# Masks of three attentions added in 32 by 32 pieces from turned copies, with new orders of all engines

### What does this kernel compute?

```python
# A0: self attention, causal mask and key mask
scores = jnp.einsum('bhqd,bhkd->bhqk', Q, K) / jnp.sqrt(jnp.float32(D_K))
scores = jnp.where(causal[None, None] & q_pad_mask, scores, -jnp.inf)
attn = jax.nn.softmax(scores, axis=-1)
x = _layer_norm(x + _merge_heads(attn @ V) @ wo, g1, b1)
...
# A2: cross attention, one mask of queries by keys for each batch
scores = jnp.where(mask[:, None, :, :] == 0, jnp.float32(NEG), scores)
...
# A5: self attention, one mask of queries by keys for all batches
scores = jnp.where(mask[None, None], -jnp.inf, scores)
```

### What does the change do?

The mask products of A0, A2 and A5 are no longer four of 128 by 128 by 512, but sixteen of 32 by 32 by 512 (`turned_masks`), for both orders of the scores. Bank j is filled by four pieces g = 0 to 3: piece g reads mask rows and identity from partition group (g + j) mod 4 and writes partition group g. For this the masks are held in four copies, turned by 32 partitions each, and also transposed. Those of A2 and A5 are turned and transposed on the host, so their loads are eight times as large; the causal mask is turned by 32 small VectorE copies at the start. In the second order A0 adds only the causal mask this way, and its key mask becomes a bias of the exponential. The raw pair masks lie in the space of the weights of F1, whose load waits until they are read. One pair mask is made on GpSimd. All engines' lists are new; below is their first part.

```diff
 TENSOR = """
-0.warm.begin.12:0 0.xT.A0.0:0 0.xT.A0.1:1 0.Q.A0.0:2 1.xT.A0.0:3 1.xT.A0.1:4 0.Q.A0.1:5 1.Q.A0.0:6 1.K.A0:7 1.Q.A0.1:0
-1.M.A0:1342 1.S.A0 0.K.A0:6 1.V.A0:7 0.V.A0:0 1.mT.A0 1.MT.A0 0.M.A0:7506 1.ST.A0 0.S.A0 1.K.A1:2 1.V.A1:4 1.PV.A0.2
-1.PV.A0.0 1.PV.A0.3 1.PV.A0.1 0.mT.A0 0.MT.A0 1.oT.A0.1:3 1.oT.A0.0:1 0.ST.A0 1.nT.A0.0:2 1.nT.A0.1:4 1.O.A0.0:3
...
+0.warm.begin.12:0 0.xT.A0.1:0 0.xT.A0.0:1 0.Q.A0.1:2 1.xT.A0.0:3 1.xT.A0.1:4 0.Q.A0.0:5 1.K.A0:6 1.Q.A0.0:7 1.Q.A0.1:0
+1.M.A0:1342 1.S.A0 1.V.A0:6 0.K.A0:7 0.V.A0:0 1.mT.A0 1.MT.A0 0.M.A0:6570 0.S.A0 1.ST.A0 1.PV.A0.0 1.PV.A0.1 0.mT.A0
+0.MT.A0 1.PV.A0.2 1.PV.A0.3 1.oT.A0.0:4 0.ST.A0 1.oT.A0.1:2 1.nT.A0.0:1 1.K.A1:3 1.nT.A0.1:4 0.PV.A0.0 1.O.A0.0:2
...
 VECTOR = """
-1.x_t.A0.0 0.q_t.A0.0 0.keys.all 1.mask.self 1.k_eo.A0 1.q_t.A0.1 1.max.A0.0 1.max.A0.1 1.max.A0.2 1.max.A0.3 0.v.A0
...
+0.x_t.A0.0 1.x_t.A0.0 0.keys.all 1.mask.self 1.q_t.A0.0 1.q_t.A0.1 0.mask.self 1.max.A0.1 1.max.A0.2 1.max.A0.3
...
+        pair_raw = [weights["F1"][:, 1024 * x:1024 * x + 1024].bitcast(I32) for x in range(B)]
+        pair_turned = per_batch("pair_turned", [128, 2, GROUPS, N], BF16)
...
+        def turned(x, s, keys_first):
+            if s == "A0":
+                return causal_t_turned if keys_first else self_turned[x]
+            return (pair_turned[x] if s == "A2" else sxs_turned)[:, int(keys_first), :, :]
...
                 load_stage(sp, "A5")
+                for x in range(B):
+                    sp.wait_ge(*made(x, "mask", "pair"))
                 load_stage(sp, "F1")
...
+                nc.gpsimd.affine_select(out=causal_t[:], in_=causal_t[:], compare_op=ALU.is_ge, fill=MASKED, base=0,
+                                        pattern=[[1, 128]], channel_multiplier=-1).then_inc(made_causal, 1)
...
+                def turned_masks(x, s, keys_first, groups):
+                    for j in groups:
+                        for g in range(4):
+                            rows_in, rows_out = group_rows((g + j) % 4), group_rows(g)
+                            mm = nc.tensor.matmul(by_head(scores(x, s, j)[rows_out, :]), id16[rows_in, rows_in],
+                                                  turned(x, s, keys_first)[rows_in, j, :].unsqueeze(1).broadcast_to([32, GH, N]),
+                                                  start=True, stop=False, skip_group_check=True)
+                    return mm
...
-                            mm = nc.tensor.matmul(dst, id16[:], mask_rows(x, s).unsqueeze(1).broadcast_to([128, GH, N]),
-                                                  start=True, stop=False, skip_group_check=True)
...
-                def masks_t(x, s, groups):
-                    for j in groups:
-                        mm = nc.tensor.matmul(by_head(scores(x, s, j)[:]), mask_rows(x, s), id16[:].unsqueeze(1).broadcast_to([128, GH, N]),
-                                              start=True, stop=False, skip_group_check=True)
...
-                        if s == "A1":
+                        if s in ("A0", "A1"):
                             act.wait_ge(keys_made, 2)
                             nc.scalar.activation(dst, scores(x, s, j)[:], ACT.Exp, bias=key_col[:, x:x + 1]).then_inc(done["act", "exp"], 1)
...
+                dve.wait_ge(made_causal, 2)
+                for turned_of, src in ((causal_turned, causal), (causal_t_turned, causal_t)):
+                    for j in range(GROUPS):
+                        for g in range(4):
+                            ins = nc.vector.tensor_copy(turned_of[group_rows((g + j) % 4), j, :], src[group_rows(g), :])
+                    ins.then_inc(turned_made, 1)
```

More of the change, by code:

```diff
@@ L45 @@
[L45 to L54, removed]
@@ new lines @@
+0.V.A2:2 1.K.A2:5 1.mT.A1 0.Q.A1.1:6 0.Q.A1.0:1 1.ST.A1 0.M.A1:1256 0.S.A1 0.V.A1:0 1.PV.A1.0 1.PV.A1.1 1.PV.A1.2
+1.PV.A1.3 1.oT.A1.0:7 0.mT.A1 1.K.A3:0 1.nT.A1.0:4 1.oT.A1.1:3 0.ST.A1 1.nT.A1.1:7 1.O.A1.0:4 1.O.A1.1 0.V.A3:3
+0.PV.A1.2 0.PV.A1.3 0.PV.A1.0 0.PV.A1.1 0.oT.A1.1:7 0.oT.A1.0:5 1.xT.F0.1:6 0.nT.A1.0:4 1.xT.F0.0:2 0.nT.A1.1:0
+0.O.A1.0:1 1.H.F0.0:5 0.O.A1.1 1.H.F0.1:7 1.Y.F0.0:4 0.xT.F0.0:6 0.xT.F0.1:2 1.Y.F0.1 0.H.F0.0:0 0.H.F0.1:1 0.Y.F0.0:5
+1.xT.A2.0:7 1.xT.A2.1:6 0.Y.F0.1 1.Q.A2.1:2 1.Q.A2.0:4 1.K.A4:0 1.M.A2:1765 1.S.A2 0.xT.A2.0:2 1.V.A4:4 0.xT.A2.1:0
@@ new lines @@
+0.K.A4:3 0.Q.A2.0:2 0.Q.A2.1:0 1.mT.A2 1.MT.A2 0.M.A2:4203 0.S.A2 1.ST.A2 1.R.A2:6 1.PV.A2.2 0.mT.A2 1.PV.A2.3
+1.PV.A2.0 1.PV.A2.1 0.MT.A2 1.oT.A2.1:5 1.oT.A2.0:7 0.ST.A2 1.nT.A2.0:1 1.nT.A2.1:7 0.R.A2:5 1.O.A2.0 1.O.A2.1
+0.PV.A2.0 0.PV.A2.1 0.PV.A2.2 0.PV.A2.3 0.oT.A2.0:1 0.oT.A2.1:0 0.K.A3:7 0.nT.A2.0:3 0.nT.A2.1:4 1.xT.A3.0:2
+1.xT.A3.1:1 0.O.A2.0 0.O.A2.1 1.Q.A3.0:0 1.Q.A3.1:6 1.M.A3:3421 1.S.A3 0.xT.A3.1:0 0.xT.A3.0:6 1.V.A3:7 0.Q.A3.1:5
+0.Q.A3.0:0 0.M.A3:6750 0.S.A3 1.wT.A3.2 1.wT.A3.0 1.wT.A3.1 1.wT.A3.3 1.PV.A3.0 1.PV.A3.1 1.PV.A3.2 1.PV.A3.3
@@ new lines @@
+1.oT.A3.0:2 1.oT.A3.1:1 0.wT.A3.1 1.nT.A3.0:3 1.nT.A3.1:4 1.O.A3.0:2 1.O.A3.1 0.wT.A3.0 0.wT.A3.2 0.wT.A3.3 0.PV.A3.0
+0.PV.A3.1 0.PV.A3.2 0.PV.A3.3 0.oT.A3.0:1 0.oT.A3.1:3 0.nT.A3.0:4 0.nT.A3.1:2 0.O.A3.0:5 1.xT.A4.1:0 0.O.A3.1
+1.xT.A4.0:6 1.Q.A4.1:7 1.Q.A4.0:1 1.S.A4:3420 0.V.A4:5 0.xT.A4.0:6 0.xT.A4.1:7 0.Q.A4.0:1 0.Q.A4.1:6 1.mT.A4
+0.S.A4:7516 1.ST.A4 1.PV.A4.0 1.PV.A4.1 0.mT.A4 1.PV.A4.2 1.PV.A4.3 1.oT.A4.0:2 1.R.A4:0 1.oT.A4.1:3 1.nT.A4.0:4
+0.ST.A4 1.nT.A4.1:2 1.O.A4.0 1.O.A4.1 0.PV.A4.0 0.PV.A4.1 0.PV.A4.2 0.PV.A4.3 0.R.A4:3 0.oT.A4.0:4 0.oT.A4.1:2
@@ new lines @@
+1.xT.A5.1:1 1.xT.A5.0:6 0.nT.A4.0:7 1.K.A5:5 0.nT.A4.1:4 0.O.A4.0 1.Q.A5.0:1 0.O.A4.1 1.Q.A5.1:6 1.M.A5:7245 1.S.A5
+0.xT.A5.0:1 0.xT.A5.1:6 1.V.A5:0 0.Q.A5.1:3 0.K.A5:6 0.Q.A5.0:1 1.mT.A5 1.MT.A5 0.M.A5:0316 0.S.A5 1.ST.A5 1.PV.A5.0
+1.PV.A5.1 0.mT.A5 1.PV.A5.2 1.PV.A5.3 0.MT.A5 1.oT.A5.0:4 1.oT.A5.1:5 0.ST.A5 1.nT.A5.1:7 1.nT.A5.0:2 0.V.A5:5
+1.O.A5.0:4 1.O.A5.1 0.PV.A5.0 0.PV.A5.1 0.PV.A5.2 0.PV.A5.3 0.oT.A5.0:7 0.oT.A5.1:2 0.nT.A5.0:5 1.xT.F1.0:6
+1.xT.F1.1:4 0.nT.A5.1:1 0.O.A5.0:0 1.H.F1.0:3 0.O.A5.1 1.H.F1.1:7 1.Y.F1.0:5 0.xT.F1.1:2 0.xT.F1.0:6 1.Y.F1.1
@@ L66 @@
+0.H.F1.0:4 0.H.F1.1:1 0.Y.F1.0:0 0.Y.F1.1
 """
 VECTOR = """
-1.x_t.A0.0 0.q_t.A0.0 0.keys.all 1.mask.self 1.k_eo.A0 1.q_t.A0.1 1.max.A0.0 1.max.A0.1 1.max.A0.2 1.max.A0.3 0.v.A0
-0.mask.self 1.q_max.A0.0 1.q_max.A0.1 0.max.A0.3 0.max.A0.2 0.max.A0.0 0.max.A0.1 1.o_raw.A0.1 0.q_max.A0.0
-0.q_max.A0.1 1.norm.A0.1 1.norm.A0.0 1.o_t.A0.1 1.sum.A0 1.stats.LN0 0.o_raw.A0.1 0.norm.A0.0 1.x_hat.LN0 0.norm.A0.1
-1.x_t.A1.0 0.k_eo.A1 0.sum.A0 0.stats.LN0 0.x_hat.LN0 1.max.A1.0 1.max.A1.2 1.max.A1.1 1.max.A1.3 0.q_t.A1.0
@@ L72 @@
[L72 to L86, removed]
@@ L87 @@
-1.o_raw.A5.1 1.norm.A5.0 0.v.A5 1.norm.A5.1 1.o_t.A5.0 1.o_t.A5.1 1.sum.A5 1.stats.LN7 0.o_raw.A5.1 0.norm.A5.0
-1.x_hat.LN7 0.norm.A5.1 1.x_t.F1.0 0.sum.A5 0.stats.LN7 0.x_hat.LN7 0.x_t.F1.0 0.x_t.F1.1 1.last.F1 0.last.F1
+0.x_t.A0.0 1.x_t.A0.0 0.keys.all 1.mask.self 1.q_t.A0.0 1.q_t.A0.1 0.mask.self 1.max.A0.1 1.max.A0.2 1.max.A0.3
+1.max.A0.0 0.v.A0 1.q_max.A0.1 1.q_max.A0.0 0.max.A0.3 0.max.A0.0 0.max.A0.1 0.max.A0.2 0.q_max.A0.1 0.q_max.A0.0
+1.norm.A0.0 1.norm.A0.1 1.k_eo.A1 1.sum.A0 1.stats.LN0 0.norm.A0.0 1.x_hat.LN0 0.norm.A0.1 0.o_t.A0.0 1.v.A1
@@ new lines @@
+1.x_t.A1.1 0.sum.A0 0.stats.LN0 0.x_hat.LN0 1.max.A1.0 1.max.A1.1 1.max.A1.3 1.max.A1.2 1.q_max.A1.1 1.q_max.A1.0
+1.k_eo.A2 0.q_t.A1.1 0.max.A1.2 0.max.A1.1 0.max.A1.0 0.max.A1.3 1.norm.A1.0 0.q_max.A1.0 0.q_max.A1.1 1.norm.A1.1
+1.o_t.A1.1 0.mask.pair 1.sum.A1 1.stats.LN1 1.k_eo.A3 1.x_hat.LN1 0.norm.A1.0 0.norm.A1.1 1.x_t.F0.1 1.x_t.F0.0
+0.sum.A1 0.stats.LN1 0.x_hat.LN1 0.x_t.F0.0 0.x_t.F0.1 1.sum.F0 1.stats.LN2 1.x_hat.LN2 0.h_t.F0.1 1.x_t.A2.1 0.sum.F0
+0.stats.LN2 1.q_t.A2.0 0.x_hat.LN2 1.max.A2.2 1.max.A2.1 1.max.A2.0 1.max.A2.3 0.k_eo.A4 1.q_max.A2.1 1.q_max.A2.0
@@ new lines @@
+0.mask.shared 0.max.A2.0 0.max.A2.1 0.max.A2.2 0.max.A2.3 0.q_max.A2.0 1.o_raw.A2.1 0.q_max.A2.1 1.norm.A2.0
+1.norm.A2.1 1.o_t.A2.0 1.o_t.A2.1 1.stats.LN3 0.norm.A2.0 0.norm.A2.1 1.x_hat.LN3 0.o_t.A2.1 1.x_t.A3.1 0.stats.LN3
+1.q_t.A3.0 0.k_eo.A3 0.x_hat.LN3 1.times.A3.2 1.times.A3.0 1.max.A3.2 1.max.A3.0 1.times.A3.1 1.max.A3.1 1.times.A3.3
+1.max.A3.3 0.times.A3.1 0.times.A3.2 0.max.A3.1 0.times.A3.0 1.top.A3 0.max.A3.0 0.times.A3.3 1.norm.A3.0 1.norm.A3.1
+0.max.A3.2 0.max.A3.3 0.less.A3.2 1.sum.A3 1.stats.LN4 0.top.A3 1.centre.LN4 1.x_hat.LN4 1.stats.LN5 0.norm.A3.0
@@ new lines @@
+0.norm.A3.1 1.x_hat.LN5 0.sum.A3 0.stats.LN4 0.centre.LN4 1.q_t.A4.0 0.x_hat.LN4 0.stats.LN5 1.max.A4.2 0.x_hat.LN5
+1.max.A4.0 0.x_t.A4.1 1.max.A4.1 1.max.A4.3 0.q_t.A4.1 1.q_max.A4.1 1.q_max.A4.0 0.max.A4.1 0.max.A4.3 0.max.A4.2
+0.max.A4.0 1.o_raw.A4.0 0.q_max.A4.1 0.q_max.A4.0 1.norm.A4.0 1.norm.A4.1 1.o_t.A4.0 1.o_t.A4.1 1.stats.LN6
+1.x_hat.LN6 0.norm.A4.0 1.x_t.A5.0 0.norm.A4.1 1.k_eo.A5 0.stats.LN6 1.carry.A4 0.carry.A4 0.x_hat.LN6 1.max.A5.3
+0.x_t.A5.0 1.max.A5.0 1.max.A5.2 1.max.A5.1 0.k_eo.A5 1.q_max.A5.1 1.q_max.A5.0 0.max.A5.1 0.max.A5.0 0.max.A5.2
@@ L89 @@
```

(51 more changed lines are left out.)

86 lines of the change are left out of this document (45 added, 41 removed).

### What does the profiler show before the change?

One profiled execution on the slowest core, in us unless ns is written; L12 is line 12 of the kernel. 1 busy time (PEld: TensorE's weight loads), 2 busy tenths in 40 slices (PEclk: granted clock), 3 DMA queues, 4 the chain that ended last, 5 costly groups with the idle time before them and its releaser, 6 DMA issues.

```text
span 181.6 us, 4488 instructions; the slowest of 8 cores (175.1 to 181.6 us)
## 1 busy us (share of the span) xinstructions
PE 161.9 (89%) x1616; PEld 120.4 (66%) x1616; DVE 108.7 (60%) x310; ACT 70.1 (39%) x173; POOL 70.3 (39%) x104
## 2 busy tenths in 40 slices
...
GB/s 120 164 192 171 325 329 245 284 364 361 351 295 256 77 0 0 5 0 0 4 0 4 0 0 4 0 2 0 4 0 4 2 0 4 0 4 0 5 29 29
DMA packets 4885, 16.49 MB, mean 91 GB/s; under 512 B 896, under 2 KB 2432, under 8 KB 3712
## 3 DMA queue, kind: packets, MB, share of 16 engines
...
...
HBM read 15.94 MB, written 0.26 MB: 89 GB/s over the span
## 4 chain that ended last, share of the span: by engine, by line
PE 66%; issue 9%; DMA 8%; DVE 5%; ACT 3%; SPq 3%; POOL 2%; DVEq 0%; POOLq 0%
PE bank L680 18%; PE bank L672 18%; DMA ctx_t<-in_ctx_t 8%; PE bank L667 7%; PE bank L737 6%; PE bank L766 6%; PE bank L781 5%; PE bank L747 3%; PE bank L727 2%; ACT probs L920 2%; POOL root L566 1%; PE bank L724 1%; SPq L480 1%; DVE neg_max L1000 1%; DVE weight L1110 1%
## 5 line engine op out<-in xcount | busy, mean ns | idle before, releaser
L1000 DVE TENSOR_REDUCE neg_max<-bank 128x4 f32<-128x512 f32 x40 | 25.0, 684 | 11.5 <-PE bank L737 11.5
L920 ACT ACTIVATE probs<-bank 128x512 f32<-128x512 f32 x40 | 20.9, 605 | 25.4 <-PE bank L766 21.3
L680 PE MATMUL bank<-x_t,weights_A 128*128 128x128 f32 x128 | 17.8, 281 | 2.5 <-ACT x_t L882 1.0
L566 POOL TENSOR_TENSOR root<-var_eps,halves 128x1 f32<-128x1 f32 x10 | 5.5, 550 | 37.4 <-DVE var_eps L1030 37.4
L680 PEld LDWEIGHTS bank<-x_t,weights_A 128*128 128x128 f32 x128 | 16.0, 191 | 5.6 <-issue 4.1
L781 PE MATMUL bank<-probs,v_one_A 128*32 128x128 f32 x384 | 16.2, 292 | 1.6 <-ACT probs L920 1.4
L672 PE MATMUL bank<-weights_A,o_t 128*128 128x256 f32 x48 | 14.3, 397 | 1.1 <-ACT o_t L934 0.5
L680 PEld LDWEIGHTS bank<-x_t,weights_F 128*128 128x128 f32 x128 | 14.9, 192 | 0.3
L680 PE MATMUL bank<-x_t,weights_F 128*128 128x128 f32 x128 | 15.1, 275 | 0.0
L672 PE MATMUL bank<-weights_F,probs 128*128 128x256 f32 x64 | 15.0, 380 | 0.0
L737 PE MATMUL bank<-k_eo_A,q_t 32*128 32x256 f32 x192 | 14.4, 416 | 0.5 <-DVE q_t L1101 0.4
...
## 6 DMA issues: line engine op xcount, KB each, us to landing
...
```

The source lines that it names most:

```text
L566: ins = nc.gpsimd.tensor_tensor(root[x][:], of, power, ALU.pow)
L680: mm = nc.tensor.matmul(dst[:, 128 * f:128 * f + 128], w[:, c, 128 * f:128 * f + 128], tokens_t[:, c, :], start=(c == 0), stop=(c == KC - 1))
L920: nc.scalar.activation(dst, scores(x, s, j)[:], ACT.Exp).then_inc(done["act", "exp"], 1)
L1000: nc.vector.tensor_reduce(group_max(x, j), src, AX_X, ALU.max, negate=True).then_inc(done["dve", "max"], 1)
```

### How fast was the old version?

| | |
|---|---|
| median of 3 runs | 183.57 us (181.64 to 184.81) |
| profiled execution: own time | 183.41 us |
| its span, slowest core | 181.6 us (cores 175.1 to 181.6) |
| TensorE matmuls busy | 161.9 us, 89%, 1616 instructions |
| weight loads busy | 120.4 us, 66% |
| VectorE busy | 108.7 us, 60%, 310 instructions |
| ScalarE busy | 70.1 us, 39% |
| GpSimd busy | 70.3 us, 39% |
| chain that ended last | PE 66%, issue 9%, DMA 8%, DVE 5%, ACT 3% |
| read from HBM | 15.94 MB |

### What was expected?

TensorE, busy 89% of the span, was taken to bound the kernel. From 183.6 us, 2.7 for the mask pieces and 3 for the new order came off and 1 for new waits was added: about 179 us, range 174.5 to 185.

### What happened to the run time?

Change in run time: +2.1%.

The changed kernel took 186.23 us (median of 4 runs), the kernel before 182.89 us beside it: a ratio of 1.0206, 95% interval 1.0149 to 1.0262. It is slower by about 3.3 us, where 179 us were forecast.

What follows compares the result with a forecast made beforehand.

Steps and rivals of the forecast that it cites:

- That TensorE bounds the kernel: Whole kernel: TensorE is busy 89% of the span, so its time saved after the context lands shortens the end nearly equally.
- The price of a set of pieces: Twelve mask sets in the attentions: each falls from 0.86 us to 0.6 to 0.65, saving 2.5 to 3 us.
- The rival with 3.44 us for a set: Mask sets: four pieces writing one bank do not overlap, kernel near 212 us; slower by over 2% had chance 0.14.
- The 32 small copies, at 0.1 us each: Start of the kernel, on VectorE: the copies just fit into a stretch where it sat idle 3.5 us.
- At most 1 us was set aside: Whole kernel: 1 us given back in the sum for the added copies, conversions and loads and other new waits.
- Delay the first x_t by up to 1 us: Start of the kernel: the 32 small VectorE copies delay the first x_t by at most 1 us.
- The new order saves the 3 us that TensorE waited for the context: Wait for the context, landing at 21.9 us: self-attention work fills TensorE's 3.5 us idle gap, about 3 us less.

### Why was the prediction wrong?

The forecast was 179 us and faster; it came out 3.3 us slower. The main cause is that what the change adds around the mask pieces costs more than the pieces give. On the fastest core of each profile, three amounts make up the 2.6 us that were measured there (175.1 to 177.7): the new orders, larger loads and conversions add 3.6 us (with wide copies and whole mask products the kernel had 178.7), the 32 small copies add 2.0 (180.7 with them, still with whole products), and the pieces take away 3.0 (to 177.7). The other way round, taking the pieces first, they give 3.4 and the copies cost 2.4. With each kernel's fastest core over all its executions in place of one profile (173.9, 177.3, 180.7 and 177.6 us) the three amounts are 3.4, 3.4 and 3.1, so each holds to about 1 us only; their signs do not change. The slowest core, which is the metric, adds somewhat to it.

**That TensorE bounds the kernel, so that time taken from it comes off the end nearly one for one: right where it could be read.** Between two norms around A2, the kernel with wide copies got 1.2 us shorter by the pieces (22.43 to 21.26 us), and TensorE was busy for 1.3 us less (21.48 to 20.21). The order of its work and its wait of 0.7 us for exponentials were the same in both.

**The price of a set of pieces, 0.6 to 0.65 us by the rate of products with 32 contracted rows, and 2.5 to 3 us saved: the sum was about right, but not for its reason.** It was 3.0 to 3.4 us. The single price was wrong: there are two. Ahead of the first scores sixteen pieces took 0.36 us from start to start, 22 ns each, where four whole products took 0.95; pieces of 32 by 32 differ in row group and in column group, and nearly all sixteen were under way at once. In the second order, half of the sets, little was saved: in A2 three banks fell from 0.66 to 0.35 us, but the transposes behind them rose from 0.44 to 0.64, and the one bank directly ahead of the products that add to it took 0.33 us with four pieces and 0.31 with one whole product. Why these two places cost so much was not tried. That the two prices made up about the forecast sum is luck.

The rival with 3.44 us for a set, in which the four pieces that write one bank take turns, did not happen: four in turn would already take 0.86 us, and all sixteen were through in 0.36. The Trainium skill, page "TensorEngine Tiling (Array Packing)", section "Restrictions and Gotchas", has it that different row tiles cannot write the same PSUM bank at the same time. In this trace four row groups write one bank, each to partitions of its own, and they overlap; the measurement decides.

**The 32 small copies, at 0.1 us each, just fit into an idle stretch of VectorE: wrong.** This is one of the two steps that failed. At most 1 us was set aside for them and other new waits together, and they cost 2.0 to 3.4 us of a quiet core's span. They took 0.2 us each, 6.3 us in all, from 3.5 to 9.8 us, while the first transpose was done near 6. The 0.1 us came from a row with two copies of 2 elements for each partition that took 0.23 us together, 0.16 each and partly overlapped, which is no price for a row of 32 copies. One copy of 128 by 512, sixteen times the data of a small one, took 0.29 us. The Trainium skill, page "VectorE: DVE Perf Modes", section "The TRN2 errata — SBUF-src ops pay a fixed extra latency per instruction", says that the extra cost is a fixed one per instruction and not a factor; the two durations agree. In the kernel before, the same copies alone gave a ratio of 1.0132 (1.0070 to 1.0194).

**"Delay the first x_t by up to 1 us": it was about 4 us, and the clock came on top.** TensorE idled 3.4 to 5.0 us and went on at the lower of its two levels (a granted clock of 0.50, which is 1.2 GHz) until about 16 us on the slowest core. With filler products in the gap the clock stayed up on seven of the eight cores, and on one of these the first masks came 1.6 us sooner than on the changed kernel's quietest core, of which 1.0 was left at the first norm. The Trainium skill, page "TensorE: Matmul & The Clock Gate", section "Part 1: The HAM clock gate (the "warmup" mystery)", has the clock follow how busy the array has lately been; this trace and the one with the filler agree.

**The new order saves the 3 us that TensorE waited for the context: wrong for the kernel as a whole, and the term that was furthest off.** This is the other step that failed. The wait of 3.5 us stood on the profiled core, 7, and on core 2 (3.3 us). The six others had none. The change did remove it, but there was nothing to gain on most cores, and these six became longer. On the contrary, with the copies and the pieces undone, the new lists, loads and conversions left the fastest core 3.6 us longer: against 3 us less in the sum, a difference of 6 us and more. 2.1 us of it lie ahead of the first norm, with up to 1.4 due to when the keys landed in those two executions, and about 0.45 in each of the three later stretches with attentions. Over all eight cores the median time to the first norm is 3.4 us longer (35.1 to 38.5), so it is not the keys of one core. Orders, loads and conversions were not separated, so which of them costs this stays open.

**The slowest core.** Half of the cores have a stretch of low clock near 120 us, before and after. It costs up to 2.7 us before and 4.1 after, between the norms around A3 and A4. This is why 1.7 us gained on a quiet core, with half of the copies moved, moved the time by less than the runs can resolve. Why the stretch became longer was not tried. On core 7 of the changed kernel, with 184.1 us nearly the slowest, TensorE also stood still for 2.8 us, up to 29.4 us, for nothing that the profile shows; in the kernels made from the changed one such waits reach 4.5 us, and in the profiled execution of the kernel before none between 12 us and the end is above 1.04. Their cause is open too.
